# A two-convolution kernel whose first image is prepared in another order

## The diff under test

The eight small transfers at the head become two: one array with the two attention weights, the pointwise weights, the identity and the depthwise taps, and one with the two group matrices. The four transfers of sign weights (w1T, w1n), which stood behind piece 1 of the image, come behind its last piece, and so do their sign, their rearrangement into W1 and their mean, which now stand beside the first steps. The last piece of two chunks becomes two of one chunk; the second image's first chunks are asked for when all pieces are in, instead of when the piece two before the last is. The tuples of the first 24 chunks are aggregated in mid-load and rewritten as one joined tuple, so that the aggregation at the end reads that one and those of 8 chunks. ScalarE instead of VectorE copies the merged weights out of PSUM. The borders of the last chunk come behind the aggregation. For chunk 0 the shifted high part comes ahead of the plain one, in smaller cuts, and VectorE instead of GpSimd computes its low part. The edge weights come behind chunk 1's normalisation, and the average of the layer's output comes one step later.

```diff
     CE = G * W
-    NPIECE = NC // PIECES if NC % PIECES == 0 else 1
-    NPIECES = NC // NPIECE
+    ENDS = list(range(2, NC, 2)) + [NC - 1, NC]
+    NPIECES = len(ENDS)
+    EARLY = 12
...
                 elif g == RING - 1:
                     sp.wait_ge(prep_done, 1)
-                    sp.wait_ge(w_rdy, 2)
+                    sp.wait_ge(w_rdy, 1)
+                    sp.wait_ge(wmean_rdy, 1)
...
             for p in range(NPIECES):
-                lo, hi = p * NPIECE, (p + 1) * NPIECE
+                lo, hi = ENDS[p - 1] if p else 0, ENDS[p]
                 sp.dma_start(ring[0:64, lo * CE:hi * CE], xv[0, 0, :, lo * G:hi * G, :]).then_inc(piece_in[p], 16)
...
-            sp.wait_ge(piece_in[NPIECES - 3], 32)
+            sp.wait_ge(piece_in[NPIECES - 1], 32)
             for g in range(NC, RING):
...
         @block.gpsimd
         def _(pool):
-            for k, src in enumerate((att, gatt)):
-                nc.gpsimd.dma_start(attx[:, k, :], src).then_inc(att_in, 16)
-            for dst, src in ((pwt, pwT), (idt, ident), (grp[:], same_group), (member[:], members), (dwt[0:C], dw),
-                             (dwt[C:128], dw)):
-                nc.gpsimd.dma_start(dst, src).then_inc(w_in, 16)
+            nc.gpsimd.dma_start(packed_in, prep).then_inc(att_in, 16)
+            nc.gpsimd.dma_start(groups_sb[:], groups).then_inc(w_in, 16)
...
-            pool.wait_ge(piece_in[1], 32)
-            for dst, src in ((w1t[0:C], w1T), (w1t[C:128], w1T), (w1m[0:C, :], w1n), (w1m[C:128, :], w1n)):
-                nc.gpsimd.dma_start(dst, src).then_inc(w1_in, 16)
             pool.wait_ge(amax_rdy, 1)
             nc.gpsimd.partition_all_reduce(wst[:, 1:2], wst[:, 0:1], 128, RMAX).then_inc(amax_all, 1)
             pool.wait_ge(w0_rdy, 2)
             nc.gpsimd.tensor_tensor(W0[:, 1], W0t, W0[:, 0], ALU.subtract).then_inc(w_rdy, 1)
-            pool.wait_ge(w_rdy, 2)
+            pool.wait_ge(w_rdy, 1)
             for edge in (0, PW - 1):
                 nc.gpsimd.memset(sg[:, :, edge:edge + 1], 0.0).then_inc(pz, 1)
                 nc.gpsimd.memset(xn[:, :, edge:edge + 1], 0.0).then_inc(pz, 1)
+            pool.wait_ge(piece_in[NPIECES - 1], 32)
+            for dst, src in ((w1t[0:C], w1T), (w1t[C:128], w1T), (w1m[0:C, :], w1n), (w1m[C:128, :], w1n)):
+                nc.gpsimd.dma_start(dst, src).then_inc(w1_in, 16)
...
             load_pieces(6, 10)
-            act.wait_ge(w1_in, 16 * 4)
-            nc.scalar.activation(w1s, w1t, ACT.Sign).then_inc(w1sign, 1)
             act.wait_ge(exps, 2)
             nc.scalar.activation(early[0:C, :], small[:, 1, 2:3], ACT.Sqrt)
-
-
-            act.wait_ge(w1sign, 1)
-            for (p0, p1), rows in ((LO, (1, 0, 2)), (HI, (2, 1, 0))):
-                for k, dy in enumerate(rows):
-                    ins = nc.scalar.activation(W1[p0:p1, :, k, :], w1s[p0:p1, 3 * dy:3 * dy + 3, :], ACT.Copy)
-            ins.then_inc(w_rdy, 1)
+            act.wait_ge(prep_mm, 1)
+            nc.scalar.activation(GT, psL[0:C, 0, 0:C], ACT.Copy)
+            nc.scalar.activation(U2[:, 0, :], psB[0:C, 0, 0:C], ACT.Copy)
+            nc.scalar.activation(U2[:, 1, :], psB[0:C, 0, 0:C], ACT.Copy).then_inc(u_rdy, 1)
+            act.wait_ge(prep_mm, 2)
+            nc.scalar.activation(MT, psB[:, 1, 0:C], ACT.Copy).then_inc(mt_rdy, 1)
+            act.wait_ge(prep_mm, 3)
+            nc.scalar.activation(GG, psL[0:C, 1, 0:2 * C], ACT.Copy).then_inc(gg_rdy, 1)
+            act.wait_ge(prep_mm, 4)
+            nc.scalar.activation(MG[:], psL[:, 0, 0:2 * C], ACT.Copy).then_inc(mg_rdy, 1)
             load_pieces(10, 12)
             act.wait_ge(mt_rdy, 1)
...
+            def sign_weights():
+
+                act.wait_ge(w1_in, 16 * 4)
+                nc.scalar.activation(w1s, w1t, ACT.Sign).then_inc(w1sign, 1)
+                act.wait_ge(w1sign, 1)
+                for (p0, p1), rows in ((LO, (1, 0, 2)), (HI, (2, 1, 0))):
+                    for k, dy in enumerate(rows):
+                        ins = nc.scalar.activation(W1[p0:p1, :, k, :], w1s[p0:p1, 3 * dy:3 * dy + 3, :], ACT.Copy)
+                ins.then_inc(w1_rdy, 1)
+
...
                 act.wait_ge(xc_rdy, n + 1)
                 if n == 0:
-                    nc.scalar.activation(xh[C:128, 0:G + 1, 1:W + 1], xc[0:C], ACT.Copy).then_inc(xh_rdy, 1)
+                    nc.scalar.activation(xh[C:128, 1:G + 1, 1:W + 1], xc[0:C, 1:G + 1], ACT.Copy).then_inc(xh_rdy, 1)
                     return
...
             for t in range(ALL):
                 if t + 1 < ALL:
                     high_of(t + 1)
+                if t == 0:
+                    sign_weights()
...
             gather_stats(0)
-            pe.wait_ge(w_rdy, 2)
+            pe.wait_ge(w_rdy, 1)
...
                 if img == 0 and a < LAG:
                     step_alone(img, Chunk(0, a), between)
+                    if a == LAG - 1:
+                        pe.wait_ge(w1_rdy, 1)
...
+            flat = bnt[:].rearrange("p n s -> p (n s)")
+            cut = 12 * ENDS[EARLY - 1]
+            first_tuples, joined, last_tuples = flat[:, 0:cut], flat[:, cut - 3:cut], flat[:, cut - 3:12 * NC]
...
             def stats_piece(p):
-                lo, hi = p * NPIECE, (p + 1) * NPIECE
+                lo, hi = ENDS[p - 1] if p else 0, ENDS[p]
                 dve.wait_ge(piece_in[p], 32)
                 for i in range(lo, hi):
                     at = place(0, i)
                     ins = bn_tuples(ring[:, at:at + CE], i)
-                    ins = take_borders(0, i) or ins
+                    if i < NC - 1:
+                        take_borders(0, i)
                 return ins
             stats_piece(0)
-            dve.wait_ge(att_in, 16 * 2)
+            dve.wait_ge(att_in, 16)
             for k in range(2):
                 link(nc.vector.reduce_max(small[:, k, 0:1], attx[:, k, :], AX.X))
                 link(nc.vector.tensor_scalar(small[:, k, 1:2], small[:, k, 0:1], -1.0, None, ALU.mult))
             stats_piece(1)
-            stats_piece(2)
             dve.wait_ge(exps, 2)
             for k in range(2):
                 link(nc.vector.reciprocal(small[:, k, 3:4], small[:, k, 2:3]))
                 ins = nc.vector.tensor_scalar(soft[:, k, :], expd[:, k, :], small[:, k, 3:4], None, ALU.mult)
             ins.then_inc(gt_rdy, 1)
-            stats_piece(3)
...
-                stats_piece(p)
-            dve.wait_ge(abs_rdy, 1)
-            nc.vector.reduce_max(wst[:, 0:1], w0tf, AX.X).then_inc(amax_rdy, 1)
-            stats_piece(11)
-            stats_piece(12)
+            for p in range(2, EARLY):
+                ins = stats_piece(p)
+                if p == 10:
+                    dve.wait_ge(abs_rdy, 1)
+                    nc.vector.reduce_max(wst[:, 0:1], w0tf, AX.X).then_inc(amax_rdy, 1)
+            link(ins)
+            link(nc.vector.bn_aggr(aggr[:], first_tuples))
+            nc.vector.memset(joined[:, 0:1], float(ENDS[EARLY - 1] * CE))
+            nc.vector.tensor_copy(joined[:, 1:2], aggr[:, 0:1])
+            nc.vector.tensor_scalar(joined[:, 2:3], aggr[:, 1:2], float(ENDS[EARLY - 1] * CE), None, ALU.mult)
+            stats_piece(EARLY)
             dve.wait_ge(amax_all, 1)
             link(nc.vector.tensor_scalar(wst[:, 2:3], wst[:, 1:2], 1e-30, None, ALU.max))
             link(nc.vector.tensor_scalar(wst[:, 3:4].bitcast(I32), wst[:, 2:3].bitcast(I32), 0x7F800000, None,
@@ -860,8 +853,32 @@
             link(nc.vector.reciprocal(wst[:, 4:5], wst[:, 3:4]))
             nc.vector.tensor_scalar(wst[:, 5:6], wst[:, 4:5], WEXP, None, ALU.mult).then_inc(scale_rdy, 1)
             nc.vector.tensor_scalar(osc[:], wst[:, 3:4], 1.0 / (WEXP * XSCALE), None, ALU.mult)
-            for p in range(13, NPIECES):
+            for p in range(EARLY + 1, NPIECES):
...
+            def edge_weights():
+                taps = dwt.rearrange("p (y x) -> p x y", y=3)
+                link(nc.vector.reduce_sum(parts6[:, 0, 0:3], taps, AX.X))
+                for (p0, p1), y in ((LO, 2), (HI, 0)):
+                    nc.vector.reduce_sum(parts6[p0:p1, 0, 3:4], dwt[p0:p1, 3 * y:3 * y + 3], AX.X)
+                    for k, dx in ((4, 2), (5, 0)):
+                        nc.vector.tensor_copy(coef[p0:p1, k:k + 1], dwt[p0:p1, 3 * y + dx:3 * y + dx + 1])
+                link(nc.vector.reduce_sum(parts6[:, 0, 4:5], parts6[:, 0, 0:3], AX.X))
+                nc.vector.tensor_scalar(coef[:, 0:1], parts6[:, 0, 4:5], float(H // 2 * W), None, ALU.mult)
+                nc.vector.tensor_scalar(coef[:, 1:2], parts6[:, 0, 3:4], -1.0, None, ALU.mult)
+                for k, dx in ((2, 2), (3, 0)):
+                    ins = nc.vector.tensor_scalar(coef[:, k:k + 1], parts6[:, 0, dx:dx + 1], -1.0, None, ALU.mult)
+                ins.then_inc(prep_done, 1)
+                dve.wait_ge(prep_done, 1)
+            def sign_weight_mean():
+                dve.wait_ge(w1_in, 16 * 4)
+                link(nc.vector.tensor_scalar(w1m, w1m, 1.0, -1.0, ALU.min, ALU.max))
```

(101 more changed lines are left out.)

19 lines of the change are left out of this document (2 added, 17 removed).

## The program it belongs to

```python
def _L0_conv_ref(x, depthwise_weights, pointwise_weights, attention_weights, global_attention_weight):
    dw = lax.conv_general_dilated(x, depthwise_weights, window_strides=(1, 1), padding=[(1, 1), (1, 1)],
                                  feature_group_count=C, dimension_numbers=('NCHW', 'OIHW', 'NCHW'))
    A = jax.nn.softmax(attention_weights, axis=1)
    att = jnp.einsum('cd,bdhw->bchw', A, dw)
    pw = jnp.einsum('kc,bchw->bkhw', pointwise_weights[:, :, 0, 0], att)
    G = jax.nn.softmax(global_attention_weight, axis=1)
    return jnp.einsum('cd,bdhw->bchw', G, pw)

def _L1_conv_ref(x, w):
    xb = jnp.sign(x)
    wc = jnp.clip(w, -1.0, 1.0)
    mean_val = jnp.mean(jnp.abs(wc), axis=(1, 2, 3), keepdims=True)
    return lax.conv_general_dilated(xb, jnp.sign(wc) * mean_val, window_strides=(1, 1),
                                    padding=((1, 1), (1, 1)), dimension_numbers=('NCHW', 'OIHW', 'NCHW'))

x = x + _L0_conv_ref(_gn(x), ...)   # _gn: 32 groups of two channels, mean and variance over each
x = x + _L1_conv_ref(_gn(x), w)
```

## Baseline

| what | us |
|---|---|
| time before, median of 3 (lowest, highest) | 1842.74 (1841.6, 1843.08) |
| the profiled execution: its own time, its span | 1842.17, 1840.4 |
| TensorE busy (matmul) | 1763.2, 96% of the span |
| VectorE, ScalarE, GpSimd busy | 1596.5, 1333.4, 580.3 |
| last four tuples of the first image begin; end at 61.21 | 58.73 |
| borders of its last chunk | 61.22 to 61.73 |
| first product of layer 0 begins | 70.55 |
| TensorE busy in the window 70 to 100 | 29.46 of 30 |
| TensorE busy in the window 100 to 1700 | 1599.98 of 1600 |

### Its profile

One profiled execution on the slowest core, in us unless ns is written; L12 is line 12 of the kernel. 1 busy time (PEld: TensorE's weight loads), 2 busy tenths in 40 slices (PEclk: granted clock), 3 DMA queues, 4 the chain that ended last, 5 costly groups with the idle time before them and its releaser, 6 DMA issues.

```text
span 1840.4 us, 76040 instructions
## 1 busy us (share of the span) xinstructions
PE 1763.2 (96%) x33132; PEld 1524.0 (83%) x33132; DVE 1596.5 (87%) x2581; ACT 1333.4 (72%) x1460; POOL 580.3 (32%) x353
## 2 busy tenths in 40 slices
PE   0499999999999999999999999999999999999997
PEld 0499998998799998999988777898989988887775
DVE  6888899888989889988898888988899888977776
ACT  2377777777677777777777777777777777777774
POOL 1233333333233332333333332333323333333331
PEclk9999999999999999999999999999999999999999
DMA  9736665566556565566655655556655566333224
GB/s 303 181 105 163 158 149 151 161 156 153 146 144 173 153 152 147 155 161 159 153 147 162 156 152 150 141 167 159 152 149 152 162 159 153 100 82 80 73 76 105
DMA packets 278623, 271.37 MB, mean 147 GB/s; under 512 B 16112, under 2 KB 278320, under 8 KB 278464
## 3 DMA queue, kind: packets, MB, share of 16 engines
q1 hardware_dynamic: 269296, 259.85, 54.0%
q10 hardware_dynamic: 8720, 8.65, 1.6%
q0 software_dynamic: 448, 0.73, 0.2%
HBM read 134.95 MB, written 134.22 MB: 146 GB/s over the span
## 4 chain that ended last, share of the span: by engine, by line
PE 95%; SPq 2%; DMA 1%; DVE 1%; issue 0%; ACT 0%; DVEq 0%; ACTq 0%
PE psA L537 82%; PE psB L537 13%; SPq L270 2%; DMA ring<-in_x 1%; PE psL L502 0%; PE psL L495 0%; DVE bnt L773 0%; DVE psL L985 0%; DVE ring L989 0%; DVE aggr L889 0%; DVE xh L1014 0%; DVE xc L946 0%; DVE pk L965 0%; ACT rnd L437 0%; DVE ring L994 0%
## 5 line engine op out<-in xcount | busy, mean ns | idle before, releaser
L537 PE MATMUL psA<-xh,W 64*64 64x512 f16 x17912 | 1545.1, 373 | 5.8 <-DVE xh L1014 5.8
L537 PEld LDWEIGHTS psA<-xh,W 64*64 64x64 f16 x17912 | 1089.4, 106 | 112.5 <-issue 41.0
L537 PE MATMUL psA<-xl,W 64*64 64x512 f16 x9216 | 978.9, 376 | 0.0
L323 POOL TENSOR_TENSOR xl<-xc,xn 128x1024 f16<-128x1024 f32 (+1 forms) x320 | 570.8, 1793 | 1185.1 <-ACT xn L400 1173.4
L537 PEld LDWEIGHTS psA<-xl,W 64*64 64x64 f16 x9216 | 587.3, 107 | 56.8 <-issue 0.4
L537 PE MATMUL psB<-pk,W 64*64 64x512 f16 (+2 forms) x4944 | 607.3, 362 | 1.4 <-DVE pk L965 1.2
L404 ACT ACTIVATE xh<-xc 64x1024 f16<-64x1024 f32 (+2 forms) x622 | 574.4, 941 | 9.2
L400 ACT ACTIVATE xn<-xc 128x1024 f16<-128x1024 f32 (+2 forms) x262 | 270.7, 1036 | 270.5 <-PE psA L537 184.4
L954 DVE SCALAR_TENSOR_TENSOR ring<-psA,columns,ring 128x1024 f32<-128x1024 f32 x256 | 328.2, 1282 | 126.9 <-PE psA L537 126.6
L773 DVE BATCH_NORM_STATS2 bnt<-ring 128x6 f32<-128x512 f32 x512 | 325.6, 681 | 31.9 <-DMA ring<-in_x 31.3
L537 PEld LDWEIGHTS psB<-pk,W 64*64 64x64 f16 x4944 | 302.3, 106 | 60.2 <-issue 35.2
(11 more groups left out here) (104 smaller groups left out, 110.1 us busy)
## 6 DMA issues: line engine op xcount, KB each, us to landing
out_y<-ring SPq DMA_DIRECT2D x511, 256.0 KB, 3.3
ring<-in_x SPq DMA_DIRECT2D x448, 256.0 KB, 3.9
ring<-in_x SPq DMA_DIRECT2D x16, 512.0 KB, 16.3
ring<-in_x ACTq DMA_DIRECT2D x16, 512.0 KB, 15.8
pk<-in_w1T POOLq DMA_DIRECT2D x2, 144.0 KB, 6.3
ring<-in_w1n POOLq DMA_DIRECT2D x2, 144.0 KB, 6.9
out_y<-ring ACTq DMA_DIRECT2D x1, 256.0 KB, 4.7
grp<-in_same_group POOLq DMA_DIRECT2D x1, 64.0 KB, 7.4
```

What stands on the lines that cost most here:

```text
L323: ins = nc.gpsimd.tensor_tensor(xl[:, slot:slot + rows, 1:W + 1], xc[:, j:j + rows], xn[:, k:k + rows, 1:W + 1], ALU.subtract)
L537: mm = pe.matmul(bank[out0:out0 + C, c0:c1], weights[src0:src0 + C, :], src[src0:src0 + C, slot:slot + rows, width[0]:width[0] + width[1]] ...
```

## Timing with the edit

The edit hardly moved the run time (-0.22%).

The changed kernel takes 1838.63 us (median of 15 runs, 1837.06 to 1839.43), the kernel before 1842.71 (15 runs, 1841.60 to 1843.18): 4.1 us less, ratio 0.9978, 95% interval 0.9970 to 0.9986. The profiled execution took 1839.17 us with a span of 1837.4, that is 3.0 us less than the profiled one of before.

The account below looks back on a forecast made before the run. TensorE, busy from its first convolution product to the end, was taken as the bound: starting 5.2 us earlier, less 0.4 and 0.8 given back, nets 4.0 us. Forecast 1838.7 us, range 1836.0 to 1841.3.

Parts of the forecast that it names:

- TensorE bounds the kernel once it has begun: From about 70.5 us to the end: TensorE busy with hardly a gap, 1763 us in all.
- The sign weights' transfers cost the load 2.5 us, the small transfers at the head some tenths more: First image's load: sign weights left for later bring the last piece about 2.5 us earlier, fewer small transfers some tenths more.
- The landing, the half piece and the backlog together give 2.7: End of the load: earlier landing and 1.2 us less behind the half-length last piece, against VectorE's backlog, counted as 2.7.
- Shorter aggregation and later borders give 1.35 and 0.5, and 0.5 comes back: After the last tuples: shorter aggregation gives 1.35 us, borders behind it 0.5; borders return 0.5 before the group's statistics.
- The shifted copy ahead of the plain ones gives 1.2: Chunk 0's copies before the first product: putting the shifted copy first starts TensorE 1.2 us earlier.
- 0.4 us lost at the first low part: Just after TensorE's start: VectorE's low part ready about 2.5 us after it, first use formerly 2.1 after; 0.4 us lost.
- 0.8 us lost at chunk 2: VectorE's edge weights, border and sign mean ahead of chunk 2, wanted 15 us after TensorE's start: another 0.8 us lost.
- small operations held behind GpSimd's low parts cost 5 to 6 us: Chunks 1 to 3, strongest way to the other side: VectorE's held operations cost TensorE 5 to 6 us, ending at 1843.5.

## Looking back

### Why the prediction came out near the measured time, and which of its steps were wrong

The main cause of the measured gain, 1842.71 to 1838.63 us, is that TensorE, which is busy from its first product to the end, begins that product 4.63 us earlier (65.92 instead of 70.55 in the two profiles), less 2.2 us by which it is then held at chunk 2. In the profiles this leaves 2.7 us at chunk 2 and 3.0 at the end. The largest part of it that was measured by itself is the sign weights' transfers taken out of the first image's load: with them put back behind its second piece (piece 1) the kernel took 1840.59 us, 2.0 more.

- **TensorE bounds the kernel once it has begun.** Right: it is busy 1763.2 us before and 1762.9 after, and a shift that exists at chunk 10 (2.8 us) is there at the end (3.0).
- **The sign weights' transfers cost the load 2.5 us, the small transfers at the head some tenths more.** The first is right in kind, a little large. The last piece lands 2.6 us earlier (58.7 to 56.1), and the gap of 5.25 us between two pieces is gone; but the kernel with only these transfers put back lost 2.0 us, and its last piece landed 1.95 later. Of the small transfers nothing shows: the second piece's tuples begin at 13.55 before and 13.60 after.
- **The landing, the half piece and the backlog together give 2.7.** Mis-sized: the last tuples end 1.9 us earlier (61.2 to 59.3). After the change the path through the load runs over the eleventh of its 17 pieces and then over VectorE without a pause, 17.68 us up to the final aggregation in all five profiles of the changed kernel and its variants in which this work was left alone. That piece comes 3.93 us behind the tenth where others take 3.0, and a half-sized last piece gives nothing to an engine that is 1.9 us behind it.
- **Shorter aggregation and later borders give 1.35 and 0.5, and 0.5 comes back.** Right for the end of the load: tuples' end to gather was 2.98 us and is 1.09, gather to chunk 0's normalisation 2.81 and is 3.19. But the aggregation in mid-load has its price on the same engine; with one aggregation at the end TensorE began 0.64 us later, counted from the eleventh piece, and the kernel took 1839.15 us, so the joining is worth about half a microsecond net.
- **The shifted copy ahead of the plain ones gives 1.2.** Wrong as a gain of the kernel. TensorE does start 1.2 us earlier by it (3.55 us from chunk 0's normalisation to the first product became 2.33). But with chunk 0's casts and low part put back as before, the kernel took 1837.92 us, not the 1839.8 that a gain of 1.2 would mean: the 1.2 us went into the wait for chunk 2, which was 0.5 there and is 1.9 in the changed kernel. The reason is that chunk 1's normalisation waits for chunk 0's low part either way, 4.86 us behind chunk 0's normalisation before and 4.92 after.
- **0.4 us lost at the first low part.** Wrong: nothing is lost there. The low part is ready 2.46 us behind the first product, as forecast. The forecast compared this with 2.1 us, where the weight load of the first low part stood; but the product itself began 2.53 us behind the first one before the change and does so after it.
- **0.8 us lost at chunk 2.** Right in kind, too small in size: chunk 2 begins 2.2 us later than TensorE could. The forecast had TensorE there 15 us behind its first product and the input at 15.8; they were 14.3 and 16.45. The input is the end of a serial chain on VectorE and ScalarE; from chunk 0's normalisation to the end of chunk 2's it takes 15.5 us, where it was 12.4. On it lie the low part (1.57), the edge weights (1.3), the border sums with one operation of 2.02 us held up, and the sign mean (1.4). With the sign mean moved behind chunk 2's normalisation the wait disappeared and the kernel took 1837.52 us, 1.1 less.
- **The other way round: small operations held behind GpSimd's low parts cost 5 to 6 us.** It happens, but only once in the first chunks and at a smaller price: the held operation took 2.02 us, where it took 1.25 before the change.

By its steps the forecast would be 5.2 less 1.2; the profiles show 4.6 less 1.6 to 1.8, that is 3.0. The measured medians differ by 4.1, because the profiled execution of the changed kernel was 0.5 us slower than its median and that of the kernel before 0.5 faster than its own. So that 1838.7 came within 0.1 of the median of 1838.63 is luck: by the profiles the start was overrated by 0.6 us and the net loss behind it underrated by 0.4 to 0.6, and the scatter of the executions covers that microsecond.

The profiles' sum closes at chunk 2: 4.63 earlier at the start, 0.24 because TensorE went through chunks 0 and 1 in 14.31 us instead of 14.55, less 2.20. The 0.24 fits the slow first products: TensorE began its groups of products 0.43 us apart for about 3.5 us before and 3.0 after, and later about 0.22 apart, at a granted clock of 1.00 throughout; half a microsecond less at half the pace is worth about that. In the eight profiles of this case that stretch lasts 3 to 5 us. In the changed kernel its length is hidden by the wait: in the profile of the kernel with one aggregation at the end it lasted 5.1 us and TensorE came to chunk 2 15.3 us behind its first product instead of 14.3, and still had to wait.

The held operation is the first of the two border sums, 128 x 6 elements. It took 2.02 us (70.57 to 72.59), where the second of the same size took 0.23; GpSimd's low part of chunk 1 ran from 70.50 to 72.56. The Trainium skill, page "GPSIMD Engine Reference", section "Specifications", says that GpSimd's interfaces to SBUF are shared with VectorE and that VectorE's instructions with two SBUF inputs contend; this operation reads two tiles in SBUF and ends with GpSimd's work, so the trace agrees. It isn't the only kind that is held: in the kernel before a copy of 64 x 2 numbers, with one input, took 1.75 us instead of 0.15 and ended at 75.93, with GpSimd's low part of chunk 1 (73.84 to 75.91):

```profile
74.18 1.75 DVE L790 COPY sums<-ring 64x2 f32<-64x2 f32 x1
```

What stays open: why the eleventh piece lands 0.4 to 1.0 us late (3.4 to 4.0 us behind the tenth, where others take 3.0). With its request by ScalarE moved ahead of the weight work, from 28.10 to 23.53, the gap was still 3.7 and the time, relative to the kernel before, unchanged. What ends the slow stretch of TensorE, and why its length differs, is open as well. Nor was it shown what each of the smaller parts gives (the two packed transfers, ScalarE's copies of the merged weights, the half-sized piece, the later request for the second image's first chunks, which moved from 52.42 to 56.12 and so no longer runs beside the last pieces).

### What to carry to other kernels

An earlier start of the bounding engine is a gain only as far as the inputs of its next steps allow: after the change, follow the serial chain of the helping engines up to the third or fourth step. What can be gained at a step is what its input comes earlier, plus the time that the input lay ready before the change; here 0.3 and 2.4 us at chunk 2, which is the 2.7 that was left of 4.63. A wait of a queue that runs ahead of the bounding work, as the weight loads do here, is a loss only if the work behind it begins later. Slack is read where the engine last ran dry, not at the end of the load: a delay ahead of that point passes on in full, and work saved behind it counts only until the engine runs dry again. Work moved out of a load onto the first steps is best put behind the input of the next step that the bounding engine reaches, not ahead of it.

### What the runs showed of the hardware

Four transfers of 144 KB that GpSimd issued in the middle of the load were followed by 6.39 us in which GpSimd waited for nothing that the profile names, before its reduction over the partitions, whose input was ready before that gap began. Its next elementwise operation began 7.08 us behind the reduction, 4.5 us after its own input. With the same transfers issued behind all of that, or some 30 us ahead of the reduction, the reduction began 0.13 us after its input. The Trainium skill, page "GPSIMD Engine Reference", section "Instruction dispatch", gives about 6 us for the first call of a freshly loaded kernel, with no visible instruction. The gap of 6.39 us fits this, but no run here isolates it: the transfers' last packets moved just before the reduction began (52.5 to 53.0, and 53.08), so a wait for them fits too.

In all eight profiles TensorE's first products of 512 columns took 0.63 us each and their groups began 0.43 us apart, for 3 to 5 us from the first product on; then they took 0.38 us and began about 0.22 apart. The granted clock shows 1.00 in these windows, so it doesn't tell the two stretches apart.
